# Expert stage of a vision tower: weights stationary, hidden units on partitions, slot tiles written out and scattered straight to the output

## The chip, the cores and the metric

One NeuronCore of a Trainium2 chip runs the whole kernel. The metric is the device time of one execution in microseconds. Five engines work side by side: PE (TensorE, with its weight loads shown as PEld), DVE (VectorE), ACT (ScalarE), POOL (GpSimd) and SP (SyncE, which here only issues DMAs). Each has its own queue of instructions, and they wait for one another on semaphores.

## The reference

The input is 8 images of 256 x 256. Three stages follow: a wavelet gate of the images and a class token, which leaves 8 x 257 rows of 256 numbers; four layers of attention and feed-forward, added to the rows; and a mixture of experts, added again. The change is in the last one:

```python
# xf: [2056, 256], the normalized rows. 4 groups of 2 experts.
macro = sigmoid(xf @ macro_w)              # [T, 4]: the best group is taken
micro = sigmoid(einsum('td,gde->tge', xf, micro_w))
micro = micro / (micro.sum(-1) + 1e-9)     # both experts of the group are used
w = (one_hot(best) * m / (m + 1e-9))[:, :, None] * micro      # [T, 8]
gate = silu(einsum('td,edf->tef', xf, gate_w))                # f = 512
up = einsum('td,edf->tef', xf, up_w)
out = einsum('te,tef,efd->td', w, gate * up, down_w)
h = h + out
```

## The kernel before

The program is three stages one behind the other: `token_stage`, `attention_stage` (a loop over layers and images) and `expert_stage`. All matmuls are made of fp16 halves: a number is split into a high half and a low half, and three terms (high x high, high x low, low x high) are summed; `TERMS` lists them as (half of the weights, half of the rows): (0,0), (0,1), (1,0).

`expert_stage` begins by loading the residual rows (`y_rows`), normalizing them (`xn_rows`), transposing them and computing the router's scores. VectorE then works out for each row its group and its `slot`: rows of one group lie together, padded to whole tiles of 128, which makes 20 slot tiles (`SLOT_TILES`) for 2056 rows. GpSimd scatters the 17 tiles of rows (256 numbers and 2 expert shares, `ROW` = 258) into `xs_dram` with indirect DMAs (line 1675). A zero fill of `xs_dram` and the loads of all expert weights (`we_sb`) run ahead of that on SyncE's queue.

Then the tile loop. For each slot tile, SyncE loads it (`xs`, two buffers), TensorE transposes it (line 1913), ScalarE and VectorE split it into halves (`xt_slots`). `gate_up` (line 1923) multiplies for each of the two experts with the rows stationary and the weights moving, 512 columns at a time, so the hidden values come out with rows on partitions. ScalarE applies silu (line 1709), VectorE multiplies gate, up and the expert's share (line 1832), TensorE transposes the result (`transpose_hidden`, line 1930), ScalarE and VectorE split it (lines 1713, 1837), and `down` (line 1939) multiplies it with the down weights, 256 columns, adding both experts in one bank. VectorE scales it into `ys` (line 1854), and SyncE stores it to `ys_dram`.

Which experts a tile uses is data: TensorE reads the group of a tile from memory into a register (line 1907) and addresses the weights by it, `we[:, bass.ds(g * E_K + k, 1), ...]`. The order of work on each engine is written by hand in the `tile` functions, two tiles a trip of a hardware loop (`slot_tiles`), 18 tiles in the loop and 2 behind it; the semaphore values for which an engine waits are computed in registers (`At`). Gate and up of one expert are issued ahead of the transposes and the down of the other.

Behind the loop GpSimd waits for all stores of `ys_dram` and gathers each row back by its slot with 17 indirect DMAs (line 1682), VectorE adds it to the residual rows (line 1863), and SyncE stores the output.

Of the kernel before, what the change touches and what calls it, by code (L numbers as in the profile page):

```python
# [18 lines left out]
F32 = mybir.dt.float32  # L19
# [25 lines left out]
ROW = D + E_K  # L45
# [19 lines left out]
def const_arrays():  # L65
# [22 lines left out]
    return {"c_lo_row": -lo_row, "c_upper": upper, "c_steps": steps, "c_row_on": row_on, "c_rT": rT, "c_hmask": hmask, "c_sel": sel, "c_ident": np.eye(P, dtype=np.float32)}  # L88
# [1436 lines left out]
def expert_stage(nc, io, keep):  # L1525
# [6 lines left out]
    with ExitStack() as ctx:  # L1532
# [10 lines left out]
        y = sb("y_rows", [P, NT, D])  # L1543
        xn = sb("xn_rows", [P, NT, ROW])
        back = xn
# [28 lines left out]
        xs = sb("xs", [P, 2, ROW])  # L1574
# [9 lines left out]
        scattered, out_done = map(sem, ("scattered", "out_done"))  # L1584
        gathered = [sem(f"gathered{i}") for i in range(B + 1)]
        xs_in, ys_out = [sem("xs_in0"), sem("xs_in1")], [sem("ys_out0"), sem("ys_out1")]
# [5 lines left out]
        x_done, x_hi, x_lo, down_done, y_ok, added = map(sem, ("x_done", "x_hi", "x_lo", "down_done", "y_ok", "added"))  # L1592
        per_expert = lambda n: [sem(f"{n}{k}") for k in range(E_K)]
        gu_done, silu_ok, h_ok, t_done, hid_hi, hid_lo = map(per_expert, ("gu_done", "silu_ok", "h_ok", "ht_done", "hid_hi", "hid_lo"))
        TERMS = ((0, 0), (0, 1), (1, 0))
        GATE, UP, DOWN = 0, 1024 // SPLIT, 2048 // SPLIT
        ZEROS = 4
# [11 lines left out]
        def slot_tiles(eng, tile):  # L1609

            with eng.Fori(0, SLOT_TILES // 2 - 1) as i:
                for parity in range(2):
                    tile(At(eng, eng.snap(i * 2 + parity)), parity, False)
            for parity in range(2):
                tile(At(eng, SLOT_TILES - 2 + parity), parity, parity == 1)

        @block.sync
        def _(sp):
            count = sp.alloc_register("sp_count3")
# [5 lines left out]
            sp.dma_start(row_on[:, :], io["c_row_on"]).then_inc(rw_in, 16)  # L1625
            sp.wait_ge(zero_ok, ZEROS)
# [5 lines left out]
            def hold(signal, n):  # L1632

                if not isinstance(n, int):
                    sp.reg_mov(count, n)
                    n = count
                sp.wait_ge(zero_ok, ZEROS)
                sp.wait_ge(signal, n)

            def load(j, parity):  # L1640
                sp.dma_start(xs[:, parity, :], io["xs"][bass.ds(j * P, P), :]).then_inc(xs_in[parity], 16)

            def tile(at, parity, last):
                if not isinstance(at.g, int):

                    hold(x_done, at(1, 1))
                    hold(h_ok[1], at(1, 1))
                    load(at(1, 2), parity)
                hold(y_ok, at(1, 1))
                sp.dma_start(io["ys"][bass.ds(at(P, 0), P), :], ys[:, parity, :]).then_inc(ys_out[parity], 16)  # L1650

            sp.wait_ge(scattered, 16 * NT)
            for j in range(2):
                load(j, j)
            slot_tiles(sp, tile)
            for b in range(B):
                sp.wait_ge(added, QT * (b + 1))
                sp.dma_start(io["out"][b, 1:S, :].rearrange("(j p) d -> p j d", p=P), y[:, QT * b:QT * b + QT, :]).then_inc(out_done, 16)
            sp.wait_ge(added, NT)
            sp.dma_start(io["out"][:, 0, :], y[0:B, NT - 1, :]).then_inc(out_done, 16)  # L1660
            sp.wait_ge(out_done, 16 * (B + 1))

        @block.gpsimd
        def _(pool):
            pool.memset(mv[:, :, :], 1.0).then_inc(zero_ok, 1)
            pool.memset(s_[:, :, :], 0.0).then_inc(zero_ok, 1)
            pool.memset(zero[:, :], 0.0).then_inc(zero_ok, 1)
            pool.memset(ones_h[:, :], 1.0).then_inc(zero_ok, 1)

            pool.wait_ge(zeros_in, 16)  # L1670
            pool.wait_ge(slot_ok, 1)
# [5 lines left out]
            pool.wait_ge(scattered, 16 * NT)  # L1677
            for i in range(2):
                pool.wait_ge(ys_out[i], 16 * SLOT_TILES // 2)
            for t in range(NT):  # L1680
                r = rows(t)
                pool.indirect_dma_start(back[0:r, t, 0:D], None, io["ys"], bass.IndirectOffsetOnAxis(slot[0:r, t:t + 1], 0)).then_inc(gathered[t // QT], 16)  # L1682

        @block.scalar
        def _(act):
# [16 lines left out]
            def rows_hi(at, parity):  # L1702
                act.wait_ge(x_done, at(1, 1))
                act.activation(xt[:, parity, 0, :, :].rearrange("p k s -> p (k s)"), bank[7][:, 0:D], ACT.Copy).then_inc(x_hi, 1)

            def silu(at, k):
                act.wait_ge(gu_done[k], at(1, 1))
                act.wait_ge(h_ok[k], at(1, 0))
                act.activation(gs[:, k, :], bank[2 * k][:, :], ACT.Silu, scale=1.0 / WS).then_inc(silu_ok[k], 1)  # L1709

            def hidden_hi(at, k):
                act.wait_ge(t_done[k], at(1, 1))
                act.activation(hid[:, k, 0, :], bank[4 + k][:, :], ACT.Copy).then_inc(hid_hi[k], 1)

            def tile(at, parity, last):
                silu(at, 1)
                hidden_hi(at, 0)
                if not last:
                    silu(At(act, at.g + 1), 0)
                hidden_hi(at, 1)  # L1720
                if not isinstance(at.g, int):
                    rows_hi(At(act, at.g + 2), parity)

            for j in range(2):
                rows_hi(At(act, j), j)
            silu(At(act, 0), 0)
            slot_tiles(act, tile)

        @block.vector
        def _(v):  # L1730
# [9 lines left out]
            v.wait_ge(rw_in, 16 * 4)  # L1740
# [3 lines left out]
            step(v.tensor_copy(upper_h[:, :], upper[:, :]))  # L1744
            v.wait_ge(h0_in, 16 * 5)
# [77 lines left out]
            def rows_lo(at, parity):  # L1823
                v.wait_ge(x_hi, at(1, 1))
                v.tensor_tensor(xt[:, parity, 1, :, :].rearrange("p k s -> p (k s)"), bank[7][:, 0:D],
                                xt[:, parity, 0, :, :].rearrange("p k s -> p (k s)"), ALU.subtract).then_inc(x_lo, 1)

            def hidden(at, parity, k):

                v.wait_ge(silu_ok[k], at(1, 1))  # L1830
                v.wait_ge(t_done[k], at(1, 0))
                v.scalar_tensor_tensor(hf[:, k, :], bank[2 * k + 1][:, :], xs[:, parity, D + k:D + k + 1], gs[:, k, :],  # L1832
                                       ALU.mult, ALU.mult).then_inc(h_ok[k], 1)

            def hidden_lo(at, k):
                v.wait_ge(hid_hi[k], at(1, 1))
                v.tensor_tensor(hid[:, k, 1, :], bank[4 + k][:, :], hid[:, k, 0, :], ALU.subtract).then_inc(hid_lo[k], 1)  # L1837

            def tile(at, parity, last):
                hidden(at, parity, 1)  # L1840
                hidden_lo(at, 0)
                if not last:
                    hidden(At(v, at.g + 1), 1 - parity, 0)
                hidden_lo(at, 1)
                if not isinstance(at.g, int):
                    rows_lo(At(v, at.g + 2), parity)
                if isinstance(at.g, int):
                    stored = 16 * (at.g // 2)
                else:

                    stored = at(8, -8 * parity)
                v.wait_ge(ys_out[parity], stored)
                v.wait_ge(down_done, at(1, 1))
                v.tensor_scalar(ys[:, parity, :], bank[6][:, 0:D], 1.0 / (WS * WS), None, ALU.mult).then_inc(y_ok, 1)

            for j in range(2):
                rows_lo(At(v, j), j)
            hidden(At(v, 0), 0, 0)
            slot_tiles(v, tile)
            for t in range(NT):  # L1860
                r = rows(t)
                v.wait_ge(gathered[t // QT], 16 * (QT if t < NT - 1 else 1))
                v.tensor_tensor(y[0:r, t, :], y[0:r, t, :], back[0:r, t, 0:D], ALU.add).then_inc(added, 1)

        @block.tensor
        def _(pe):
# [49 lines left out]
            def gate_up(at, parity, k, g):  # L1916
                if k == 0:
                    pe.wait_ge(x_lo, at(1, 1))
# [135 lines left out]
```

## Time and profile before

| | |
|---|---|
| median of 3 runs | 2742.26 us (2740.16 to 2742.55) |
| the profiled execution | 2745.39 us, of which the span of instructions is 2743.6 |
| mean granted clock of TensorE | 0.952 |
| busy, share of the span | PE 81%, DVE 66%, ACT 59%, POOL 43% |
| token stage | to about 147 us |
| attention stage | to about 2430 us |
| expert stage | the last 314 us, of which the tile loop is 2524.9 to 2715.4 |

### The profile page before, as it was taken

How to read it: one execution, taken by the hardware profiler on the slowest of the kernel's cores; microseconds unless marked ns; L12 is line 12 of the kernel's file. 1: busy time of each engine (PE TensorE's matmuls, PEld its weight loads, DVE VectorE, ACT ScalarE, POOL GpSimd, SP SyncE). 2: the span in 40 equal slices, each digit the busy share in tenths (PEclk: the TensorE clock that was granted, in tenths of full speed). 3: DMA queues.
4: the chain of work that ended last, by engine and by line, in shares of the span. 5: the costliest groups of instructions: out<-in, count | busy, mean ns of one | idle time of the engine just before them, and what ended most of it. 6: DMA issues, size and time to landing. Idle time of an engine off the chain costs nothing. (4 is left out here: it accounts for less than half of the span.)

```text
span 2743.6 us, 61300 instructions
## 1 busy us (share of the span) xinstructions
PE 2226.3 (81%) x19212; PEld 1642.7 (60%) x19213; DVE 1816.4 (66%) x5470; ACT 1611.9 (59%) x5053; POOL 1188.4 (43%) x2202
## 2 busy tenths in 40 slices
PE   0159988899888989988988988898888889733995
PEld 0136666666666666666666666666666666522663
DVE  8727777777667777776677777776767677643333
ACT  2137766666566766766666666666666666611221
POOL 3035545554455555555455555444555455102002
PEclk9589999999999999999999999999999999965998
DMA  5333333345634333445443333454433333065002
GB/s 168 92 108 102 92 91 91 91 106 137 164 102 101 91 91 91 107 118 132 130 104 96 92 92 94 125 131 133 107 91 92 91 91 93 27 165 161 27 29 77
DMA packets 386322, 282.99 MB, mean 103 GB/s; under 512 B 44880, under 2 KB 360392, under 8 KB 385376
## 3 DMA queue, kind: packets, MB, share of 16 engines
q1 hardware_dynamic: 379552, 262.37, 37.1%
q10 hardware_dynamic: 4864, 12.68, 1.3%
q0 software_dynamic: 1600, 4.23, 0.5%
q8 instruction: 147, 2.41, 0.4%
q14 instruction: 159, 1.30, 0.1%
HBM read 120.30 MB, written 57.82 MB: 65 GB/s over the span
## 5 line engine op out<-in xcount | busy, mean ns | idle before, releaser
L1241 ACT ACTIVATE E<-E,nb 128x257 f32<-128x257 f32 x1024 | 512.1, 507 | 38.6 <-DVE nb L1409 38.4
L962 PE MATMUL bk<-hin,w_sb 128*128 128x257 f16 x3072 | 424.4, 274 | 19.2 <-ACT rel L1179 7.8
L1409 DVE CUSTOM_DVE_ANT_0 E<-bk,cb 128x257 f32<-128x257 f32 x1024 | 390.5, 419 | 69.0 <-PE bk L1055 68.2
L1371 DVE TENSOR_TENSOR pt<-bk,pt 128x512 f16<-128x512 f32 x512 | 354.2, 692 | 64.1 <-ACT pt L1228 57.8
L1010 PE MATMUL bk<-ident,E 128*128 128x128 f32 x2048 | 322.9, 280 | 85.3 <-ACT E L1241 61.5
L962 PEld LDWEIGHTS bk<-hin,w_sb 128*128 128x128 f16 x3072 | 294.9, 97 | 74.7 <-ACT rel L1179 12.5
L1010 PEld LDWEIGHTS bk<-ident,E 128*128 128x128 f32 x2048 | 221.8, 141 | 164.9 <-ACT E L1241 151.5
L1228 ACT ACTIVATE pt<-bk 128x512 f16<-128x512 f32 x512 | 305.9, 597 | 6.2 <-PE bk L1010 6.2
L914 POOL TENSOR_SCALAR wf<-wf 128x256 f32<-128x256 f32 x216 | 93.0, 431 | 455.6 <-DMA wf<-in_w_dram 285.3
L858 POOL TENSOR_SCALAR rq<-rel 128x257 f16<-128x257 f32 x256 | 104.7, 409 | 404.1 <-ACT rel L1179 403.7
L1054 PE MATMUL bk<-kh,qs 128*128 128x257 f16 x1024 | 254.8, 275 | 11.6 <-DMA kl<-rk 11.2
L1155 PE MATMUL bk<-hres,w_sb 128*128 128x257 f16 x1536 | 195.7, 280 | 75.9 <-DVE hres L1483 41.7
L1055 PE MATMUL bk<-kl,qs 128*128 128x257 f16 x1024 | 254.5, 275 | 0.0
L1022 PE MATMUL bk<-pt,vs 128*64 128x257 f16 x3072 | 227.3, 285 | 24.5 <-DVE x L1455 24.3
L1155 PEld LDWEIGHTS bk<-hres,w_sb 128*128 128x128 f16 x1536 | 142.0, 99 | 136.2 <-DVE hres L1483 57.3
L1241 ACT ACTIVATION_READ_ACCUMULATOR E<-E,nb 128x1 f32 x1024 | 203.1, 198 | 0.0
L1022 PEld LDWEIGHTS bk<-pt,vs 128*64 128x64 f16 x3072 | 154.1, 112 | 80.9 <-DVE x L1455 52.0
L1164 PE MATMUL bk<-pt,w_sb 128*128 128x257 f16 x1536 | 185.0, 274 | 17.4 <-DVE pt L1495 15.7
L922 POOL TENSOR_TENSOR wh<-wf,wh 128x256 f16<-128x256 f32 x264 | 182.0, 690 | 22.1
L1134 PE MATMUL bk<-o,w_sb 128*128 128x257 f16 x1536 | 180.7, 273 | 0.1
L860 POOL TENSOR_TENSOR rk<-rel,rk 128x257 f16<-128x257 f32 x256 | 169.5, 662 | 21.3
L860 POOL TENSOR_TENSOR rq<-rel,rq 128x257 f16<-128x257 f32 x256 | 168.3, 658 | 21.3
(270 smaller groups left out, 4381.4 us busy)
## 6 DMA issues: line engine op xcount, KB each, us to landing
qs<-rq SPq DMA_DIRECT2D x256, 128.5 KB, 3.5
kh<-rk SPq DMA_DIRECT2D x256, 128.5 KB, 3.3
kl<-rk SPq DMA_DIRECT2D x256, 128.5 KB, 3.5
wf<-in_w_dram SPq DMA_DIRECT2D x168, 128.0 KB, 2.7
w_split_dram<-wh SPq DMA_DIRECT2D x168, 128.0 KB, 2.2
w_sb<-w_split_dram SPq DMA_DIRECT2D x18, 1024.0 KB, 7.5
wf<-in_we_dram SPq DMA_DIRECT2D x96, 128.0 KB, 2.4
we_split_dram<-wh SPq DMA_DIRECT2D x96, 128.0 KB, 1.7
```

Source lines behind the costliest of these rows:

```text
L860: pool.tensor_tensor(dst[:, 1, j % NP, :], rel[:, s % 2, :], dst[:, 0, j % NP, :], ALU.subtract).then_inc(proj_lo, 1)
L962: r = mm(bank[4 + s % 2][:, 0:S], wcol(a, C_QKV, k, 3 * HD, chunk_at(s)), hin[:, m, k, :], start=i == 0, stop=i == 5)
L1010: r = pe.transpose(bank[2 + h % 2][:, (kt * QT + qt) * P:(kt * QT + qt + 1) * P], E[:, h % 2, qt, kt * P:(kt + 1) * P], ident[:, :])
L1022: mm(o[DH * s_:DH * (s_ + 1), 0:S], vs[:, a, kt, h * DH:(h + 1) * DH], pt[:, h, m, kt, :], start=kt + i == 0, stop=False)
L1054: mm(bank[qt][:, 0:S], q, kh[:, h, :], start=True, stop=False)
L1055: mm(bank[qt][:, 0:S], q, kl[:, h, :], start=False, stop=True).then_inc(s_done, 1)
L1155: r = mm(bank[FB[j % 3]][:, 0:S], wcol(a, C_1, k, DF, j), hmid[:, m, k, :], start=i == 0, stop=i == 5)
L1164: r = mm(bank[4 + m_][:, 0:S], wcol(a, C_2, c, D, m_), hid[:, m, c, :], start=c + i == 0, stop=(c == FC - 1 and i == 2))
L1228: act.activation(pt[:, h, 0, :, 0:IMG], bank[2 + h % 2][:, :].rearrange("p (k s) -> p k s", k=QT), ACT.Copy).then_inc(p_hi, 1)
L1241: act.activation(E[:, h % 2, qt, :], E[:, h % 2, qt, :], ACT.Exp, bias=nb[:, 2 * h + qt:2 * h + qt + 1], scale=-1.0, accum_out=sums[:, qt, ...
L1371: v.tensor_tensor(pt[:, h, 1, :, 0:IMG], bank[2 + h % 2][:, :].rearrange("p (k s) -> p k s", k=QT), pt[:, h, 0, :, 0:IMG], ALU.subtract).t ...
L1409: v.tensor_tensor_reduce(E[:, h % 2, qt, :], bank[qt][:, 0:S], cb[:, h, :], -SCORE, 3e38, ALU.add, ALU.min, nb[:, 2 * h + qt:2 * h + qt + ...
```

## The change

The tile loop is written out: no hardware loop, and all waits are on constants. Work is counted in 40 units, one expert of one tile each. `gate_up` makes the weights the stationary operand, in pieces of 128 hidden units, and the transposed rows the moving one (128 columns), so the hidden units come out on partitions; the transposes of the hidden values go. The expert's share is no longer multiplied into the hidden values: `down` leaves the two experts in two halves of a bank, and `finish` multiplies each by its share and adds the residual. For that a slot row carries three things more: the row's place in the output (`HOME`), a zero, and the residual row (`REST`), so that `ROW` grows from 258 to 514 numbers; slots that hold no row have a place beyond the output. GpSimd scatters each finished tile to the output, where places beyond it are dropped; `ys_dram`, the gathers and the additions behind the loop go. `xs` has four buffers instead of two.

```diff
-ROW = D + E_K
+UNITS = SLOT_TILES * E_K
+HOME, REST = D + E_K, D + E_K + 2
+ROW = REST + D
+XB = 4
...
-        y = sb("y_rows", [P, NT, D])
+        y = xn[:, :, REST:ROW]
...
+            sp.dma_start(homes[:, :], io["c_home"]).then_inc(rw_in, 16)
...
+            for j in range(SLOT_TILES):
+                if j >= XB:
+                    sp.wait_ge(y_ok, j - XB + 1)
+                load(j)
...
+            for j in range(SLOT_TILES):
+                pool.wait_ge(place_ok, j + 1)
+                pool.wait_ge(y_ok, j + 1)
+                pool.indirect_dma_start(io["out"].rearrange("b s d -> (b s) d"), bass.IndirectOffsetOnAxis(home[:, j % 2, :], 0),
+                                        ys[:, j % 2, :], None, bounds_check=TOKENS - 1, oob_is_err=False).then_inc(out_done[j % 2], 16)
...
+            for u in range(UNITS):
+                act.wait_ge(gu_done, u + 1)
+                if u >= 2:
+                    act.wait_ge(h_ok, u - 1)
+                act.activation(gs[:, u % 2, :], bank[2 * (u % 3)][:, :], ACT.Silu, scale=1.0 / WS).then_inc(silu_ok, 1)
+                act.wait_ge(h_ok, u + 1)
+                if u >= 2:
+                    act.wait_ge(down_done, u - 1)
+                act.activation(hid[:, u % 2, 0, :], hf[:, u % 2, :], ACT.Copy).then_inc(hid_hi, 1)
+                if u % 2 == 0 and u // 2 + 1 < SLOT_TILES:
+                    rows_hi(u // 2 + 1)
...
+            v.tensor_copy(xn[:, :, HOME], homes[:, :]).then_inc(home_ok, 1)
...
+            step(v.tensor_scalar(share[:, :, :, :], share[:, :, :, :], 1.0 / (WS * WS), None, ALU.mult))
...
+            def finish(j):
+                if j >= 2:
+                    v.wait_ge(out_done[j % 2], 16 * (j // 2))
+                v.tensor_copy(home[:, j % 2, :], xs[:, j % XB, HOME:HOME + 1]).then_inc(place_ok, 1)
+                v.wait_ge(down_done, 2 * j + 2)
+                v.scalar_tensor_tensor(ys[:, j % 2, :], bank[6][:, 0:D], xs[:, j % XB, D:D + 1], xs[:, j % XB, REST:ROW],
+                                       ALU.mult, ALU.add).then_inc(y_half, 1)
+                v.wait_ge(y_half, j + 1)
+                v.scalar_tensor_tensor(ys[:, j % 2, :], bank[6][:, D:2 * D], xs[:, j % XB, D + 1:D + 2], ys[:, j % 2, :],
+                                       ALU.mult, ALU.add).then_inc(y_ok, 1)
...
+            for u in range(UNITS):
+                v.wait_ge(silu_ok, u + 1)
+                v.tensor_tensor(hf[:, u % 2, :], bank[2 * (u % 3) + 1][:, :], gs[:, u % 2, :], ALU.mult).then_inc(h_ok, 1)
+                v.wait_ge(hid_hi, u + 1)
+                v.tensor_tensor(hid[:, u % 2, 1, :], hf[:, u % 2, :], hid[:, u % 2, 0, :], ALU.subtract).then_inc(hid_lo, 1)
+                if u % 2 == 0 and u // 2 + 1 < SLOT_TILES:
+                    rows_lo(u // 2 + 1)
+                if u % 2 and u >= 3:
+                    finish((u - 3) // 2)
+            finish(SLOT_TILES - 1)
...
+            def choose(j):
+                pe.reg_mov(of_tile[j % 3], pe.value_load(group[0:1, j:j + 1], min_val=0, max_val=E_G - 1))
+            def expert(u):
+                return pe.snap(of_tile[u // 2 % 3], min_val=0, max_val=E_G - 1) * E_K + u % 2
...
-                for first, bk in ((GATE, 2 * k), (UP, 2 * k + 1)):
-                    for i, (q, (a, m)) in enumerate((q, t) for q in range(KC) for t in TERMS):
-                        w = we[:, bass.ds(g * E_K + k, 1), first + q * FCH:first + (q + 1) * FCH, a, :]
-                        r = mm(bank[bk][:, :], xt[:, parity, m, q, :], w.rearrange("p e j c -> p (e j) c"), start=i == 0, stop=i == 5)
-                r.then_inc(gu_done[k], 1)
+                e = expert(u)
+                for first, bk in ((GATE, 2 * (u % 3)), (UP, 2 * (u % 3) + 1)):
+                    for f in range(EFC):
+                        for i, (q, (a, m)) in enumerate((q, t) for q in range(KC) for t in TERMS):
+                            w = we[:, bass.ds(e, 1), first + q * FCH + f // 2, a, f % 2 * P:f % 2 * P + P]
+                            r = mm(bank[bk][:, f * P:(f + 1) * P], w.rearrange("p e c -> p (e c)"), xt[:, j % 2, m, q, :], start=i == 0, stop=i == 5)
+                r.then_inc(gu_done, 1)
...
-            def transpose_hidden(at, k):
...
+            for u in range(UNITS):
+                gate_up(u)
+                if u >= 2:
+                    down(u - 2)
+                if u % 2 == 0 and u // 2 + 1 < SLOT_TILES:
+                    choose(u // 2 + 1)
+                    transpose_rows(u // 2 + 1)
+            for u in range(UNITS - 2, UNITS):
+                down(u)
```

## Rows read from the trace of the kernel before

**Rows 1.** Chain before the tile loop: start us, us, what.

```profile
2516.61 0.96 POOL xs_dram L1675
...
2517.88 1.98 DMA xs_dram<-xn_rows,slot
...
2519.88 1.99 DMA xs<-xs_dram
...
2522.12 0.67 PE ex L1913 x2
...
2524.90 5.20 PE ex L1923 x13
```

**Rows 2.** Timeline behind the tile loop: start, us, engine, what, idle before.

```profile
2715.45 0.43 DVE L1854 TENSOR_SCALAR ys<-ex 128x256 f32<-128x256 f32 x1 [1.73 <-PE ex L1939]
...
2718.55 1.01 POOL L1682 DMA_INDIRECT xn_rows<-ys_dram,slot  x1 [199.80 <-DMA ys_dram<-ys]
...
2741.75 0.31 SPq L1660 DMA_DIRECT2D out_dram<-y_rows  x1
```

**Rows 3.** Two slot tiles as a window: busy us (and instructions), clock, DMA.

```profile
2563.40:2582.10 18.70, 18.27 (x117) 11.51 (x116) 7.09 (x12) 5.11 (x10) 0.00 (x0) 1.00 0.10 27
```

**Rows 4.** TensorE's timeline in one slot tile.

```profile
2557.80 2.75 PE L1923 MATMUL ex<-we_sb,xt_slots 128*128 x12
2560.39 0.60 PE L1930 MATMUL ex<-ident,hidden_f 128*128 128x128 f32 x4
...
2563.86 1.47 PE L1939 MATMUL ex<-we_sb,hidden 128*128 x12
...
2565.74 1.48 PE L1939 MATMUL ex<-we_sb,hidden 128*128 x12 [0.20 <-DVE hidden L1837]
```

**Rows 5.** Line 1923 whole: durations in ns (min/median/max), first and last start.

```profile
L1923 PEldq FUSED_REGOPS  x320: 46/46/79, 2524.8 to 2708.1; - x160
```

**Rows 6.** Line 1939, windows 2562.79 to 2563.51 and 2562.80 to 2563.50.

```profile
L1939 PEldq FUSED_REGOPS  x7: 46/46/46, 2562.8 to 2563.5; - x7
...
L1939 PEldq FUSED_REGOPS  x5: 46/46/46, 2562.9 to 2563.4; - x5
```

**Rows 7.** Line 1939, window 2562 to 2564.

```profile
L1939 PEldq FUSED_REGOPS  x8: 46/46/60, 2562.6 to 2563.5; - x8
```

**Rows 8.** Lines 1907 and 1919: what TensorE's queue does beside matmuls.

```profile
L1907 PEldq FUSED_REGOPS  x38: 42/151/165, 2522.7 to 2691.5; - x38
L1907 PEldq TENSOR_LOAD <-group x20: 297/300/492, 2522.1 to 2691.1; - x20
...
L1919 PEldq EVENT_SEMAPHORE  x20: 51/51/51, 2524.7 to 2699.3; - x20
```

**Rows 9.** Groups by line, 2525 to 2712: busy, mean ns, idle before.

```profile
L1832 DVE SCALAR_TENSOR_TENSOR hidden_f<-ex,xs,gate_silu 128x512 f32<-128x512 f32 x40 | 30.0, 751 | 92.6 <-ACT gate_silu L1709 92.6
L1837 DVE TENSOR_TENSOR hidden<-ex,hidden 128x512 f16<-128x512 f32 x39 | 26.6, 681 | 0.0
...
L1709 ACT ACTIVATE gate_silu<-ex 128x512 f32<-128x512 f32 x40 | 23.9, 597 | 120.8 <-PE ex L1923 120.8
L1713 ACT ACTIVATE hidden<-ex 128x512 f16<-128x512 f32 x39 | 23.1, 591 | 0.0
```

**Rows 10.** Timeline: a DMA issue of SyncE and one step of VectorE.

```profile
2446.43 0.43 SPq L1625 DMA_DIRECT2D row_on<-in_c_row_on_dram  x1
...
2492.86 0.18 DVE L1809 TENSOR_SCALAR route_val<-route_top 128x17 f32<-128x17 f32 x1 [0.16 <-DVE group L1806]
```

**Rows 11.** DMA issues, 2430 to 2744: count, KB, us to landing.

```profile
xs_dram<-zero_row SPq DMA_DIRECT2D x1, 2580.0 KB, 12.4
```

**Rows 12.** TensorE's timeline in the router's matmuls.

```profile
2477.52 3.81 PE L1894 MATMUL ex<-rw,xT_cols 128*128 128x12 f16 x136 [1.54 <-DVE xT_cols L1761]
```

**Rows 13.** Windows in the attention stage, columns as in rows 3.

```profile
2181.30:2184.70 3.40, 1.77 (x22) 1.12 (x22) 1.73 (x5) 1.60 (x5) 2.15 (x4) 1.00 0.40 89
2184.70:2188.10 3.40, 3.40 (x48) 2.16 (x46) 2.01 (x6) 1.85 (x6) 0.00 (x0) 1.00 0.80 170
```

More of the change, by code:

```diff
@@ L87, in const_arrays @@
     row_on = (p[:, None] < B).astype(np.float32)
-    return {"c_lo_row": -lo_row, "c_upper": upper, "c_steps": steps, "c_row_on": row_on, "c_rT": rT, "c_hmask": hmask, "c_sel": sel, "c_ident": np.eye(P, dtype=np.float32)}
+    home = np.zeros((P, NT), np.float32)
+    for t in range(NT - 1):
+        home[:, t] = t // QT * S + 1 + t % QT * P + p
+    home[:, NT - 1] = p * S
+    return {"c_lo_row": -lo_row, "c_upper": upper, "c_steps": steps, "c_row_on": row_on, "c_home": home, "c_rT": rT, "c_hmask": hmask, "c_sel": sel, "c_ident": np.eye(P, dtype=np.float32)}
 def token_stage(nc, io, keep):
@@ L1542, in expert_stage @@
         ha = sb("ha", [P, B, 2, KC, S], F16)
-        y = sb("y_rows", [P, NT, D])
         xn = sb("xn_rows", [P, NT, ROW])
-        back = xn
+        y = xn[:, :, REST:ROW]
+        homes = sb("homes", [P, NT])
         xT = sb("xT_cols", [P, 2, KC, TOKENS], F16)
@@ L1583, in expert_stage @@
         ha_in, h0_in, rw_in, we_in, zeros_in = map(sem, ("ha_in", "h0_in3", "rw_in", "we_in", "zeros_in"))
-        scattered, out_done = map(sem, ("scattered", "out_done"))
-        gathered = [sem(f"gathered{i}") for i in range(B + 1)]
-        xs_in, ys_out = [sem("xs_in0"), sem("xs_in1")], [sem("ys_out0"), sem("ys_out1")]
+        scattered = sem("scattered")
+        out_done = [sem("out_done0"), sem("out_done1")]
+        xs_in = [sem(f"xs_in{i}") for i in range(XB)]
         zero_ok, identh_ok, res_done, h1_ok, var_ok, y0_ok, ln_ok, xn_ok = map(sem, (
@@ L1591, in expert_stage @@
         eq_ok, rank_done, slot_ok, weights_ok = map(sem, ("eq_ok", "rank_done", "slot_ok", "weights_ok"))
-        x_done, x_hi, x_lo, down_done, y_ok, added = map(sem, ("x_done", "x_hi", "x_lo", "down_done", "y_ok", "added"))
-        per_expert = lambda n: [sem(f"{n}{k}") for k in range(E_K)]
-        gu_done, silu_ok, h_ok, t_done, hid_hi, hid_lo = map(per_expert, ("gu_done", "silu_ok", "h_ok", "ht_done", "hid_hi", "hid_lo"))
+        x_done, x_hi, x_lo, gu_done, silu_ok, h_ok, hid_hi, hid_lo, down_done = map(sem, (
+            "x_done", "x_hi", "x_lo", "gu_done", "silu_ok", "h_ok", "hid_hi", "hid_lo", "down_done"))
+        place_ok, y_half, y_ok, home_ok, zeros_set = map(sem, ("place_ok", "y_half", "y_ok", "home_ok", "zeros_set"))
         TERMS = ((0, 0), (0, 1), (1, 0))
         GATE, UP, DOWN = 0, 1024 // SPLIT, 2048 // SPLIT
-        ZEROS = 4
+        ZEROS = 5
         FCH = E_F // SPLIT
@@ L1630, in _, with load @@
                              io["we_split"][e * E_CHUNKS:(e + 1) * E_CHUNKS].rearrange("j p t c -> p j (t c)")).then_inc(we_in, 16)
[L1632 to L1650, printed above, removed]
-            sp.wait_ge(scattered, 16 * NT)
[L1653 to L1661, printed above, removed]
+            def load(j):
+                sp.dma_start(xs[:, j % XB, :], io["xs"][j * P:(j + 1) * P, :]).then_inc(xs_in[j % XB], 16)
+            sp.wait_ge(scattered, 16 * NT)
+            for j in range(SLOT_TILES):
+                if j >= XB:
+                    sp.wait_ge(y_ok, j - XB + 1)
+                load(j)
+            for i in range(2):
+                sp.wait_ge(out_done[i], 16 * SLOT_TILES // 2)
         @block.gpsimd
@@ L1666, in _ @@
             pool.memset(s_[:, :, :], 0.0).then_inc(zero_ok, 1)
-            pool.memset(zero[:, :], 0.0).then_inc(zero_ok, 1)
+            pool.memset(zero[:, :], 0.0).then_inc(zeros_set, 1)
+            pool.wait_ge(zeros_set, 1)
+            pool.memset(zero[:, HOME:HOME + 1], float(2 * TOKENS)).then_inc(zero_ok, 1)
+            pool.memset(xn[:, :, HOME + 1:REST], 0.0).then_inc(zero_ok, 1)
             pool.memset(ones_h[:, :], 1.0).then_inc(zero_ok, 1)
             pool.wait_ge(zeros_in, 16)
+            pool.wait_ge(zero_ok, ZEROS)
+            pool.wait_ge(home_ok, 1)
             pool.wait_ge(slot_ok, 1)
@@ L1675, in _ @@
                 pool.indirect_dma_start(io["xs"], bass.IndirectOffsetOnAxis(slot[0:r, t:t + 1], 0), xn[0:r, t, :], None).then_inc(scattered, 16)
[L1677 to L1682, printed above, removed]
+            for j in range(SLOT_TILES):
[3 more added lines that the diff above has]
+                                        ys[:, j % 2, :], None, bounds_check=TOKENS - 1, oob_is_err=False).then_inc(out_done[j % 2], 16)
         @block.scalar
@@ L1700, in _, with rows_hi @@
             nc.scalar.preload_act_table(ACT.Silu)
[L1702 to L1727, printed above, removed]
+            def rows_hi(j):
+                act.wait_ge(x_done, j + 1)
+                act.activation(xt[:, j % 2, 0, :, :].rearrange("p k s -> p (k s)"), bank[7][:, j % 2 * D:j % 2 * D + D], ACT.Copy).then_inc(x_hi, 1)
+            rows_hi(0)
+            for u in range(UNITS):
[9 more added lines that the diff above has]
+                    rows_hi(u // 2 + 1)
         @block.vector
@@ L1835, in hidden_lo @@
[L1835 to L1863, printed above, removed]
+            def rows_lo(j):
+                v.wait_ge(x_hi, j + 1)
+                v.tensor_tensor(xt[:, j % 2, 1, :, :].rearrange("p k s -> p (k s)"), bank[7][:, j % 2 * D:j % 2 * D + D],
+                                xt[:, j % 2, 0, :, :].rearrange("p k s -> p (k s)"), ALU.subtract).then_inc(x_lo, 1)
@@ L1901, in _ @@
             mm(bank[3][:, 0:NT * E_G], ones_h[:, :], flat, start=True, stop=True).then_inc(rank_done, 1)
-            of_tile = [pe.alloc_register("group_even"), pe.alloc_register("group_odd")]
-            def chosen(j):
-                return pe.value_load(group[0:1, bass.ds(j, 1)] if not isinstance(j, int) else group[0:1, j:j + 1], min_val=0, max_val=E_G - 1)
-            def transpose_rows(at, parity, loads):
-                pe.wait_ge(xs_in[parity], loads)
-                pe.wait_ge(x_lo, at(1, 0))
+            of_tile = [pe.alloc_register(f"group_of{i}") for i in range(3)]
@@ L1926, in transpose_hidden @@
-            def transpose_hidden(at, k):
-                pe.wait_ge(h_ok[k], at(1, 1))
-                pe.wait_ge(hid_lo[k], at(1, 0))
-                for f in range(EFC):
-                    r = pe.transpose(bank[4 + k][:, f * P:(f + 1) * P], hf[:, k, f * P:(f + 1) * P], ident[:, :])
-                r.then_inc(t_done[k], 1)
-            def down(at, k, g):
-                pe.wait_ge(hid_lo[k], at(1, 1))
-                if k == 0:
-                    pe.wait_ge(y_ok, at(1, 0))
-                for i, (f, (a, m)) in enumerate((f, t) for f in range(EFC) for t in TERMS):
-                    w = we[:, bass.ds(g * E_K + k, 1), DOWN + f, a, :].rearrange("p e c -> p (e c)")
-                    r = mm(bank[6][:, 0:D], hid[:, k, m, f * P:(f + 1) * P], w, start=k + i == 0, stop=(k == E_K - 1 and i == EFC * 3 - 1))
-                if k == E_K - 1:
-                    r.then_inc(down_done, 1)
@@ L1943, in tile, with gate_up @@
-            def tile(at, parity, last):
-                g = pe.snap(of_tile[parity], min_val=0, max_val=E_G - 1)
-                ahead = not isinstance(at.g, int)
-                gate_up(at, parity, 1, g)
-                transpose_hidden(at, 0)
-                if not last:
-                    at1 = At(pe, at.g + 1)
-                    gate_up(at1, 1 - parity, 0, pe.snap(of_tile[1 - parity], min_val=0, max_val=E_G - 1))
-                if ahead:
-                    at2 = At(pe, at.g + 2)
-                    g2 = chosen(at(1, 2))
-                transpose_hidden(at, 1)
-                down(at, 0, g)
-                if ahead:
-                    transpose_rows(at2, parity, at(8, 32 - 8 * parity))
-                down(at, 1, g)
-                if ahead:
-                    pe.reg_mov(of_tile[parity], g2)
+            def gate_up(u):
+                j = u // 2
+                if u % 2 == 0:
+                    pe.wait_ge(x_lo, j + 1)
+                if u >= 3:
+                    pe.wait_ge(h_ok, u - 2)
+                e = expert(u)
[5 more added lines that the diff above has]
+                r.then_inc(gu_done, 1)
@@ new lines, in down @@
+            def down(u):
+                j, k = divmod(u, 2)
+                pe.wait_ge(hid_lo, u + 1)
+                if k == 0 and j:
+                    pe.wait_ge(y_ok, j)
+                e = expert(u)
+                for i, (f, (a, m)) in enumerate((f, t) for f in range(EFC) for t in TERMS):
+                    w = we[:, bass.ds(e, 1), DOWN + f, a, :].rearrange("p e c -> p (e c)")
+                    r = mm(bank[6][:, k * D:(k + 1) * D], hid[:, u % 2, m, f * P:(f + 1) * P], w, start=i == 0, stop=i == EFC * 3 - 1)
+                r.then_inc(down_done, 1)
@@ L1962, in _ @@
             pe.wait_ge(we_in, 16 * E_N)
             pe.wait_ge(slot_ok, 1)
-            for j in range(2):
-                transpose_rows(At(pe, j), j, 16)
-                pe.reg_mov(of_tile[j], chosen(j))
-            gate_up(At(pe, 0), 0, 0, pe.snap(of_tile[0], min_val=0, max_val=E_G - 1))
-            slot_tiles(pe, tile)
+            choose(0)
+            transpose_rows(0)
+            for u in range(UNITS):
[5 more added lines that the diff above has]
+                    transpose_rows(u // 2 + 1)
```

33 lines of the change are left out of this document (9 added, 24 removed).

## The prediction, made before the changed kernel was run

> **What bounds the kernel now.** I read the page first (who is busy when), then windows and the chain of waits of the last 300 us, the only part the diff touches, and last TensorE's own queue, because the change multiplies its instructions. The expert stage runs from about 2430 us to 2743.6. Its chain is: loads and routing, seventeen scatters that GpSimd issues 1.27 us apart (2516.61 to 2517.88), the last one's landing and load of the first slot tile, two transposes, the first gate/up matmul at 2524.90 [rows 1]; twenty slot tiles until the last `ys` at 2715.45; then a store, seventeen gathers and the output [rows 2]. That is 190.6 us for the tiles and 28.2 us behind them.
>
> In the tile loop a window of two tiles is 18.7 us long and TensorE is busy for 18.3 of them at a granted clock of 1.00 [rows 3]: a tile is 9.35 us and TensorE bounds it. Its order of work shows the price of each piece [rows 4]: twelve 512-column gate/up matmuls take 2.59 us (216 ns each, 0.42 ns per column), four fp32 transposes 0.44 us (110 ns each), twelve 256-column down matmuls 1.31 us (109 ns each). Per tile 24 + 24 + 8 + 2 such instructions give 5.18 + 2.62 + 0.88 + 0.22 = 8.9 us, and the rest is a wait of 0.2 us and small gaps. VectorE and ScalarE need 7.1 and 5.1 us in two tiles [rows 3], so they are far from the bound.
>
> What that view hides is TensorE's sequencer. The expert's weights are addressed by a register, and line 1923 issues 320 register instructions (FUSED_REGOPS) for its 480 matmuls: two for every three, since two of three terms use the same weights [rows 5]. Line 1939 repeats that with 8 for the 12 matmuls of a group [rows 7]. In one down group seven of them lie in a window of 0.76 us counted to the end of its edges, and only five when each edge is moved in by 10 ns [rows 6]. A row is counted where it overlaps the window and the first lasts 46 ns, so the six gaps sum to 0.75 to 0.77 us: **124 to 128 ns from one to the next**. This is with one or with two matmuls between them, so the matmuls themselves pass at no visible price. All eight of that group span 0.9 us, 129 ns a gap [rows 7]. They ran a microsecond ahead of their matmuls (2562.6 against 2563.86 [rows 4, 7]), so this is the sequencer's own pace and not TensorE's. Today it costs nothing: 32 register instructions per tile are 4.1 us beneath 8.9 us of matmuls.
>
> **The change, part by part.**
>
> *Gate/up with the weights stationary.* Instead of 12 matmuls of 512 columns there are 48 of 128 columns per expert and tile. The columns are the same, so the array needs the same 2.6 us (48 x 54 ns). But the weights now come in 128x128 pieces: 2 (gate, up) x 4 pieces x 2 chunks x 2 halves (hi, lo) = 32 distinct addresses, again two per three matmuls. With the 8 of the down projection that is 40 register instructions a unit (one expert of one tile), 80 a tile, where there were 32. At 127 ns (between the 124 to 128 of the bracket and the 129 of a whole group) 80 are 10.16 us. To that come, in the sequencer: reading the tile's group, 0.70 us (a load of 0.30, a register instruction of 0.15, an assertion, and the 78 ns that lie between 46 ns of work and the 124 ns step, three or four times [rows 8]); three waits that stand as instructions of their own, 51 ns and the same gap, 0.39 us at most, I take 0.32; and 15 ns more on the first register instruction of four groups. Sum 11.25 us a tile.
>
> *The array in the same tile.* 96 x 54 ns + 24 x 109 ns + 2 x 110 ns = 8.0 us, the eight transposes of the hidden rows (0.88 us) being gone. So the sequencer (11.25) takes the bound from the array (8.0), and the saved transposes are worth nothing. ScalarE's two passes (0.60 + 0.59 us [rows 9]) and VectorE's two (0.75 and 0.68) a unit stay beneath 5.6 us; the software pipeline runs two units deep, so the down of unit u-2 finds its hidden ready.
>
> *Static waits instead of counters in a loop.* They remove per tile two or three register instructions and every second tile a branch. These are not among the 11.25 us and were hidden before; nothing is gained.
>
> *Loop in sum.* Twenty tiles x 11.25 = 225, less the group and transposes that the last tile doesn't issue (0.8) and the three last downs (3 x 1.03), 221.1 us to the end of the last gate/up. Then it drains: silu 0.60, product 0.7, hi 0.59, lo 0.68 and hops, then two 0.43-us passes that finish tile 18, on which the next down waits: 4.0 us; two downs of 1.35. That is 227.8 + 0.2 for the array's lag = 228.0 against 190.6: **+37.4 us**. At the start the clock is lower (13 matmuls of 512 columns took 5.20 us, 400 ns each [rows 1], so 100 ns for 128 columns), where 48 matmuls take 4.8 us against 4.1 of sequencing; this lag is caught up within the next unit.
>
> *Output scattered straight.* The tail loses the store of `ys`, sixteen of seventeen gathers, the additions and the stores. What stays after the last down: two dependent passes of VectorE (2 x 0.45), hops 0.4, one indirect DMA issued in 1.01 us [rows 2], a landing (2.0 us as in [rows 1]) and 0.3 to end: 4.6 us against 28.2, **-23.6 us**. The other nineteen scatters cost GpSimd 1 us each every 11 us and lie under the loop; if VectorE waited for one of them, that would show as `out_done` waits.
>
> *Wider rows in front.* One more DMA ahead of the routing constants delays their landing, on which VectorE waits, by an issue of 0.43 us [rows 10]. A scaling of the shares and a copy of the homes are 0.18 us each [rows 10] with their gaps 0.4. Rows of 2056 bytes instead of 1032: scatters are paced by GpSimd's issue as long as twice the bytes still fit in 1.27 us; the last landing and the first load move twice the bytes, +0.5 each as an estimate from 1.98 and 1.99 us that hold a fixed part (0 to 2 each). The zero fill grows by 2.6 MB ahead of the expert weights; they come about 9 us later (2580 KB took 12.4 us [rows 11]) and end near 2504, still ahead of 2519. On the other side only one transpose stands before the first gate/up: 2522.12 to 2524.90 shrinks by 0.9. Sum **+0.9 us** (0 to +4).
>
> **Total**: 0.9 + 37.4 - 23.6 = +14.7. The profiled execution took 2745.39 us, 1.8 over its span and 3.1 over the median of the runs shown (2742.26). I add the difference to the median: 2757. From 2743.6 the span should go to 2758.3.
>
> The decision hangs on one number. The loop may grow by 22.7 us before the kernel gets slower, and 1600 register instructions pass, so the break-even is 127 - 14.7/1.6 = 118 ns a step. The bracket says at least 124, which still gives +10.
>
> **Rivals.**
> A. *The register instructions do not pace it* (fewer of them are issued, or they overlap). Then the array binds: 8.0 us a tile, loop 163 us, total 0.9 - 27.8 - 23.6 = -50: **2692**. For it: in every row of before they are hidden. Against it: 124 ns holds for every neighbouring pair in [rows 6], and 32 distinct addresses a unit follow from the code. It decides below 118 ns a step. Chance 0.07.
> B. *The pair of weight load and 128-column matmul has a floor of its own.* A router stretch of before has 136 pairs with 128x128 weights in 3.81 us, 28 ns a pair [rows 12], so loading weights can't cost more than that; with 54 ns of columns no floor above is visible. The Trainium skill ("TensorE: Matmul & The Clock Gate", Back-to-back issue gap) gives about 81 ns for a sustained pair at 128 columns. By that rule the array would need 96 x 81 + 2620 + 220 ns = 10.6 us a tile, an estimate that remains under the sequencer's 11.25 and alters the result only if A holds too. As a mechanism of this kernel, weight loads that are not hidden, it would bind at about 10.6 us a tile: loop 214.8, total +1.5: **2744**. Chance 0.04.
> C. *A register instruction for each matmul* (the weight load no longer shares the address): 120 a tile, 15.2 + 1.1 = 16.3 us, loop about 330: **2857**. Against it is 320 for 480 in [rows 5]. Chance 0.05.
> D. *The clock falls*, since the array would work 8.0 of 11.25 us (71%). At 1.2 GHz the array's 8.0 us are 16.0, the loop some 320, up to **2849** if it stayed. Against it: at 2181.3 us, with TensorE busy 1.77 of 3.40 us, the clock stayed at 1.00 through the next stretch [rows 13]. Chance 0.06.
>
> **How the numbers follow.** Main case 0.78, centre 2757. Its own bounds: 124 ns gives -4.8 us; 135 ns (a few steps of a group with a wait are longer) +13; the front +3; the drain and tail +-2: 2748 to 2775, and it can spread a little past either end. The range 2744 to 2784 holds nearly all of it and B, 0.8 in all, and leaves A, C and most of D out. A difference under 0.2% (5.5 us) can't be told from no change here. Slower by more: the main case less 0.02, with C and D: 0.87. Within: B and that 0.02: 0.06. Faster: A, 0.07.
>
> **What would show it.** In the profile after: 1600 FUSED_REGOPS for the two weight lines, 124 to 130 ns apart without a break; TensorE's array with idle time put down to issue between gate/up matmuls, at clock 1.00; a tile every 11.0 to 11.5 us; nobody waiting on `out_done`; end some 5 us after the last down; first gate/up near 2526. I am wrong if the steps are under 118 ns or fewer than 40 a unit (then it is faster), if a matmul follows another at 81 ns with the sequencer ahead (B), or if the clock row shows halves inside the loop (D).

## The result and the profile after

| | before | after |
|---|---|---|
| median | 2742.41 us (2740.16 to 2746.22) | 2771.37 us (2769.45 to 2773.75) |
| ratio after / before | | 1.0105, 95% interval 1.0087 to 1.0122 |
| span of the profiled execution | 2743.6 us | 2769.2 us |
| first gate/up to the end of the last down | 190.6 us | 241.1 us |
| from there to the end | 28.2 us | 6.2 us |

The kernel is 29 us slower. The forecast was 2757 with a range of 2744 to 2784. The direction and the places are right, but the change is nearly twice the forecast one (+29.0 for +14.7 us): the loop is longer than forecast.

The chain of waits of the kernel after, ahead of the tile loop (start us, us, what), against [rows 1]:

```profile
2515.41 2.15 DMA xs_dram<-xn_rows,slot
2517.57 2.59 DMA xs<-xs_dram
2520.21 0.70 PE ex L1883 x2
...
2521.94 4.99 PE ex L1897 x48
```

From the start of the stage's first load (2427.03 after, 2429.53 before) to the first gate/up it takes 94.9 us, before 95.4. The wider rows cost 0.2 us in the landing and 0.6 us in the load. Only one tile is transposed ahead of the loop instead of two, and that gives 1.25 us back: from the landed load to the first gate/up it is 1.78 us, where it was 3.03.

The same chain behind the last gate/up, against [rows 2]:

```profile
2755.95 0.64 ACT hidden L1701
...
2756.61 0.69 DVE hidden L1823
...
2757.36 0.40 DVE ys L1812
...
2757.79 0.50 DVE ys L1815
...
2758.55 4.46 PE ex L1908 x24
...
2763.04 0.50 DVE ys L1812
...
2763.56 0.50 DVE ys L1815
...
2764.17 0.51 issue
2764.68 1.21 POOLq L1541
```

The gathers, additions and stores are gone. Two things are to be seen: TensorE stood idle for 2.7 us before the last 24 down matmuls, and those took 4.46 us, 186 ns each on average instead of 109.

Windows of the kernel after (busy us and instructions of PE, PEld, DVE, ACT, POOL; clock; DMA), against [rows 3]:

```profile
2600.00:2622.00 22.00, 21.09 (x226) 16.68 (x224) 8.09 (x16) 5.67 (x10) 1.97 (x2) 1.00 0.12 39
2758.50:2763.10 4.60, 4.45 (x24) 3.11 (x24) 0.06 (x1) 0.00 (x0) 0.98 (x1) 0.63 0.03 6
```

TensorE shows 21.09 of 22 us busy in the loop, nearly as full as before. That number misleads: a lone matmul is shown for its whole passage (227 ns), while in `static_all` below matmuls of the same shape follow one another every 56 ns. The weight-load number beside it (PEld) does tell the two apart: 16.68 of 22 us here, 76%, and 38.46 of 40 us, 96%, in the same matmuls of `static_all`.

The clock of the last 4.6 us was 0.63 on average. It was still 1.00 in the pause ahead of them:

```profile
2755.90:2758.50 2.60, 0.00 (x0) 0.00 (x0) 1.69 (x5) 0.63 (x1) 0.00 (x0) 1.00 0.00 0
```

Shorter windows show 0.50 from 2758.7 to 2761.7 and 1.00 from 2762.2 on, so about two thirds of these matmuls ran at 1.2 GHz, and the rest at 2.4. The register instructions aren't the reason: `static_all`, which has none, shows the same pause of 2.6 us and the same 4.46 us behind it.

What TensorE's queue does, by line (durations in ns, first and last start), against [rows 5] and [rows 7]:

```profile
L1876 PEldq FUSED_REGOPS  x80: 73/78/88, 2521.8 to 2759.6; - x80
...
L1897 PE MATMUL ex<-xt_slots,we_sb x1920: 219/227/314, 2521.9 to 2754.1; 128*128 128x128 f16 x192
L1897 PEldq FUSED_REGOPS  x1240: 46/46/46, 2522.0 to 2754.0; - x178
...
L1908 PEldq FUSED_REGOPS  x280: 46/46/46, 2535.5 to 2760.6; - x140
L1908 PEldq ALU_OP  x20: 32/32/42, 2541.8 to 2759.7; - x20
```

1240 + 280 + 80 = 1600 register instructions, as counted ahead (the 80 are the first of each group, which also takes the expert's register), and 20 single ALU operations that were not counted ahead. Their pace is in this row of line 1897, window 2598.00 to 2600.85: the first starts at 2598.04, and the 22nd at 2600.7.

```profile
L1897 PEldq FUSED_REGOPS  x22: 46/46/46, 2598.0 to 2600.7; - x22
```

21 gaps in 2.67 us are 127 ns each. No engine waits for a scatter. GpSimd waits for VectorE, and what TensorE still waits for in the loop, apart from the end, is "issue": nothing that the profile shows but its own queue (engine, line, waited for, us in total, times, longest; window 2530 to 2752):

```profile
POOL out_dram L1667 <- DVE ys L1815: 215.2, 18, 30.4
...
PEld ex L1883 <- issue: 10.2, 18, 0.7
...
PEld ex L1897 <- issue: 3.2, 17, 0.2
```

### The profile page after: what moved, and what is told of

Read it like the earlier page. It is cut to its first block and busy times, and to the rows that moved or that the text cites. A ratio compares the mean times of both kernels' runs of the same rounds, so it can differ in the third digit from the quotient of the medians.

```text
span 2769.2 us, 64395 instructions
## 1 busy us (share of the span) xinstructions
PE 2269.3 (82%) x20492; PEld 1709.4 (62%) x20492; DVE 1821.4 (66%) x5495; ACT 1616.7 (58%) x5053; POOL 1193.9 (43%) x2207
## 3 DMA queue, kind: packets, MB, share of 16 engines
q14 instruction: 160, 1.31, 0.1%
## 5 line engine op out<-in xcount | busy, mean ns | idle before, releaser
L1164 PEld LDWEIGHTS bk<-hres,w_sb 128*128 128x128 f16 x1536 | 141.7, 99 | 134.6 <-DVE hres L1492 57.7
```

What stands on the lines that cost most here:

```text
L1164: r = mm(bank[FB[j % 3]][:, 0:S], wcol(a, C_1, k, DF, j), hmid[:, m, k, :], start=i == 0, stop=i == 5)
```

## The experiments

Seven kernels were run, each beside runs of the kernel before on the same chip. The times below are medians, and the difference is taken to the median of before in the same session (2744.94 us for `static_all`, `static_down`, `terms_apart` and `rows_stationary`, 2745.13 for the others; 2742.41 in the session of the result). On that scale the kernel after is +29.0.

| kernel | us | to before | ratio, 95% interval |
|---|---|---|---|
| static_all | 2703.39 | -41.6 | 0.9838 to 0.9871 |
| static_down | 2734.37 | -10.6 | 0.9953 to 0.9976 |
| terms_apart | 2773.54 | +28.6 | 1.0080 to 1.0115 |
| address_each | 3044.23 | +299.1 | 1.1062 to 1.1099 |
| before_static | 2741.71 | -3.4 | 0.9975 to 0.9994 |
| rows_stationary | 2721.61 | -23.3 | 0.9909 to 0.9942 |
| transpose_between | 2712.35 | -32.8 | 0.9853 to 0.9887 |

**static_all: take the registers away.**

```diff
-                return pe.snap(of_tile[u // 2 % 3], min_val=0, max_val=E_G - 1) * E_K + u % 2
+                return u // 2 % 4 * E_K + u % 2
...
-                            w = we[:, bass.ds(e, 1), first + ...]
+                            w = we[:, e:e + 1, first + ...]
```

> The kernel after, but the experts of a tile are constants ((u // 2) % 4 picks the group), so the weights have fixed addresses and the 1600 register instructions of the loop are gone; the rows are multiplied with the wrong experts. Everything else, the 2400 matmuls and weight loads included, stays. Theory S (the sequencer's register instructions pace the loop): the array binds at 8.0 us a tile instead of 11.8, the loop shrinks by about 75 us, time 2695 (2688 to 2708), 128-column matmuls about 54 ns apart. Rival W (the pair of weight load and 128-column matmul has a floor of its own near 81 ns): 10.6 us a tile, about 2747. Rival F (fetching the written-out code paces it): close to 2771, since only one instruction in four goes.

Measured: 2703.39 us, 70.6 less than the kernel after on the common scale. The chain of waits in its loop (start us, us, what):

```profile
2572.31 2.68 PE ex L1897 x48
2574.99 1.31 PE ex L1908 x12
2576.30 2.68 PE ex L1897 x48
2578.98 1.36 PE ex L1908 x12
2580.34 0.22 PE ex L1883 x2
2580.55 2.68 PE ex L1897 x48
```

A tile is 8.24 us (2572.31 to 2580.55), 48 gate/up matmuls 2.68 us, 56 ns each. So the array's need had been sized about right (8.0), no floor of 81 ns shows in this stream (W falls), and code written out runs at the array's pace once it holds no register instructions (F falls as a bound of its own). The 70.6 us are not the whole price of 1600 register instructions, since below 8.24 us a tile the array binds.

**static_down: take a fifth of them away.** The same edit in `down` alone.

> The kernel after with constant experts in the down projection alone (wrong down weights for most tiles); gate and up keep the register. 64 register instructions a tile instead of 80. Theory S: 320 fewer at 124 to 132 ns each, -40 to -42 us: 2730. Rivals W and F: no more than a few us of change, 2765 to 2771.

Measured: 2734.37 us, 39.6 less than the kernel after. For 340 fewer instructions in that queue (320 and the 20 ALU operations) that is 116 ns each, a little less than a step. That the difference is array time which now shows (a static down group takes 1.31 us in the chain of waits) is argued, not measured apart. S holds.

**terms_apart: more of them, by the order of terms.**

```diff
-        TERMS = ((0, 0), (0, 1), (1, 0))
+        TERMS = ((0, 0), (1, 0), (0, 1))
```

> The kernel after with the expert stage's three terms in the order (0,0), (1,0), (0,1) instead of (0,0), (0,1), (1,0): the same matmuls and sums, but neighbours no longer use the same weights, so each matmul needs an address of its own and there are 120 register instructions a tile instead of 80. Theory S: 800 more at 124 to 132 ns, +99 to +106 us: 2873. Rival W: the matmuls are the same, 2771. Rival F: one instruction in eight is added, at most +25 us.

Measured: 2773.54 us, the time of the kernel after. Neither theory is hit by that, because the dose was not given: the count of line 1897 is the same.

```profile
L1897 PEldq FUSED_REGOPS  x1240: 46/46/46, 2525.6 to 2757.7; - x178
```

A computed address is kept and used again when another one lay between, not only by a neighbour. The order of the three terms is free.

**address_each: more of them, by force.**

```diff
-                e = expert(u)
...
-                            w = we[:, bass.ds(e, 1), first + ...]
+                            w = we[:, bass.ds(expert(u), 1), first + ...]
```

> The kernel after with the expert's register taken anew for every matmul of gate, up and down, so that no computed address can be kept for the next one: 120 register instructions a tile instead of 80, the same matmuls, the same results. (Reordering the terms had left the count of register instructions at 80 a tile, so it had not set the dose.) Theory S: 800 more at 124 to 132 ns, +99 to +106 us: 2873. Theory W (the matmuls and weight loads pace the loop): 2771. If addresses are kept across takings, the count in the profile stays and so does the time.

Measured: 3044.23 us. It moved far more than forecast, and the queue says why (lines 1876 and 1896, then windows as above):

```profile
L1876 PEldq FUSED_REGOPS  x2400: 62/73/83, 2526.3 to 3036.2; - x185
...
L1896 PEldq ALU_OP  x920: 32/32/42, 2535.0 to 3025.5; - x184
```

```profile
2600.00:2640.00 40.00, 38.85 (x197) 20.82 (x196) 5.76 (x11) 4.22 (x8) 1.97 (x2) 0.63 0.08 21
...
2900.00:2940.00 40.00, 39.18 (x202) 21.32 (x200) 7.83 (x16) 4.95 (x10) 1.97 (x2) 0.63 0.08 21
```

2400 register instructions that last 73 instead of 46 ns, and 920 ALU operations in gate/up and 240 in down: 3560 for 1620. The time is 270 us above the kernel after, 139 ns for each added instruction, a mean over two kinds. The matmuls are the same 2400, and all take their weights by a register in both kernels; so it is the instructions that cost time, and not the kind of address. They set the time at this dose too. The size of the forecast (+99 to +106 us) was wrong because the dose was.

The lower clock (0.63) can't be what spaced the matmuls here. One came every 203 ns (197 in 40 us, of which 36 were of 256 columns), while at the head of the loop of the kernel after, at a clock of 0.54, 48 matmuls of 128 columns took 4.99 us, 104 ns each. What the clock added to the 270 us was not measured apart.

**before_static: take them away where they are hidden.**

```diff
-                        w = we[:, bass.ds(g * E_K + k, 1), first + q * FCH:first + (q + 1) * FCH, a, :]
+                        w = we[:, k:k + 1, first + q * FCH:first + (q + 1) * FCH, a, :]
```

> The kernel before with constant experts (0 and 1) in gate, up and down, so 640 register instructions of its tile loop go; it multiplies most rows with the wrong experts. Theory S says that they are hidden beneath 216-ns matmuls there: a tile stays at 9.35 us or loses at most the 0.2 us wait, 2738 to 2742. A rival that says register instructions cost time wherever they stand: 640 x 0.124 = 79 us less, 2665.

Measured: 2741.71 us, 3.4 less than before (ratio 0.9985), 0.17 us a tile, about the wait of 0.2 us in [rows 4]. The trace of before shows that wait (window 2525 to 2712; 3.5 us of it lie between 2530 and 2700), and the trace of before_static has no wait of TensorE between 2530 and 2700:

```profile
PE ex L1939 <- DVE hidden L1837: 3.9, 19, 0.4
```

640 register instructions cost 3.4 us beneath 216-ns matmuls and would cost 79 if they paced anything.

**rows_stationary: the rest of the change alone.** The changed kernel with gate/up as before:

```diff
-                            w = we[:, bass.ds(e, 1), first + q * FCH + f // 2, a, f % 2 * P:f % 2 * P + P]
-                            r = mm(bank[bk][:, f * P:(f + 1) * P], w.rearrange("p e c -> p (e c)"), xt[:, j % 2, m, q, :], ...)
+                        w = we[:, bass.ds(g * E_K + k, 1), first + q * FCH:first + (q + 1) * FCH, a, :]
+                        r = mm(bank[bk][:, :], xt[:, j % 2, m, q, :], w.rearrange("p e j c -> p (e j) c"), ...)
...
+            def transpose_hidden(j, k):
```

> The kernel after (written out, wide slot rows with residual and place, each tile scattered straight to the output, constant waits), but gate and up as in the kernel before: rows stationary, weights moving 512 columns, hidden rows transposed, the share multiplied into the hidden rows, one pass for the output. 32 register instructions a tile. Theory S with the tail's gain as its own term: the loop as before (190.5 us), tail some 22 us shorter than before, front within 1 us: 2720 (2716 to 2726). Rival: the wide rows, the scatters or the written-out code lengthen the loop by themselves, then it comes out above 2730.

Measured: 2721.61 us, 23.3 less than before. One tile of it in the chain of waits, from one gate/up of the second expert to the next:

```profile
2564.53 2.59 PE ex L1907 x12
2567.12 0.44 PE ex L1915 x4
2567.56 2.60 PE ex L1907 x12
2570.18 0.61 ACT gate_silu L1697
2570.82 0.75 DVE hidden_f L1819
2571.57 0.61 DVE hidden L1824
2572.43 1.47 PE ex L1925 x12
2573.90 2.59 PE ex L1907 x12
```

The tile is 9.37 us (2564.53 to 2573.90), as in the kernel before, and from the first gate/up to the end of the last down it is 190 us for 190.6. So wide rows, scatters under the loop and code written out lengthen nothing here, and the shorter tail (5.6 us, where it was 28.2) is a gain that stands by itself.

**transpose_between: take the wait of that chain away.** Between 2570.18 and 2572.43 the path runs over silu, product and split.

```diff
                 hidden_hi(j, 0)
+                hidden_hi(j, 1)
                 if j + 1 < SLOT_TILES:
                     silu(j + 1, 0)
-                hidden_hi(j, 1)
...
                 for first, bk in ((GATE, 2 * k), (UP, 2 * k + 1)):
+                    if first == UP:
+                        between()
...
                 if j + 1 < SLOT_TILES:
-                    gate_up(j + 1, 0)
+                    gate_up(j + 1, 0, lambda: transpose_hidden(j, 1))
...
-                transpose_hidden(j, 1)
```

VectorE's `hidden_lo(j, 1)` moves in the same way.

> rows_stationary with the transposes of the second expert's hidden rows moved between the gate and the up half of the next tile's first unit, and the two passes that split them ahead of that unit's silu on ScalarE and VectorE. The 0.5 us for which the second down waits on the low half in each tile should go: 20 x 0.45 = -9 us, 2713. Rival: the transposes now wait for the hidden product, whose chain has only 1.7 us from the end of the unit before; then the wait moves and nothing is gained, 2720.

Measured: 2712.35 us, 9.5 less than rows_stationary on the common scale, and TensorE is busy without a gap:

```profile
2600.00:2640.00 40.00, 40.00 (x257) 25.57 (x256) 16.21 (x31) 11.73 (x22) 4.92 (x5) 1.00 0.17 48
```

This is the fastest version that still picks the experts by the data, 32.8 us faster than the kernel before and 61.8 faster than the changed one.

## Why the prediction came out as it did

- **The mechanism** was right: the register instructions ahead of the stationary weights pace the loop. Taking them away gives 70.6 us back (static_all), a fifth of them 39.6 (static_down); where they stand beneath long matmuls they cost nearly nothing (before_static).
- **The array's term** (8.0 us a tile) measured 8.24.
- **The sequencer's term** (11.25 us a tile, measured 11.8) was too small. From 2521.94 to the end of the last gate/up it took 232.4 us, forecast 221.1. Less nineteen readings of the group (0.75 us each by their starts; forecast 0.70) and some 55 waits of 0.11, 212 us are left for 1576 register instructions: 134.6 ns a step where I took 127. That is +12 us and the term that was mis-sized. Two things are in it, by the starts in the queue. First, the 1440 steps inside groups have a median of 124 ns, which is what the bracket had said, but a mean of 131.7. In the loop of before the mean of such steps is 130 (561 of them, one above 400 ns left out), so the one group of [rows 6] and [rows 7] was a poor sample, and most of this part could have been read ahead. Second, the first register instruction of each group, which also takes the expert's register, lasts 73 to 88 ns and is followed only after some 160, and the 20 ALU operations add about 125 each: together some 5 us, of which the forecast had 1.2 (15 ns on each of 80).
- **What stretches the steps** is open. In the written-out loop about one step in eight is longer, mostly 150 to 215 ns and 32 instructions of the queue apart, and about one in ninety is 295 ns, most of them some 250 instructions apart. The instruction queue's traffic points to the fetching of code, here for 2530 to 2750 us after, and 2530 to 2710 before:

```profile
q8 instruction: 24, 0.39, 0.7%
```

```profile
q8 instruction: 2, 0.03, 0.1%
```

  Code is fetched in the written-out loop and hardly at all in the hardware loop. The trace of rows_stationary, written out but with the matmuls of before, bears on it: 30 of its 480 steps inside groups last 190 ns or more, 46 of 1440 after, and 5 of 562 in the hardware loop of before. So the long steps come with written-out code and not with the short matmuls. That it is the fetching is argued from the regular distance; the changed tile loop was not tried as a hardware loop. By the means above (131.7 against 130 ns) it is worth no more than about 3 us here.
- **The drain** (4.0 us + two downs of 1.35) measured 8.7 instead of 6.7: the wait for `finish` of tile 18 was 4.2 us to the start of the down, but the 24 matmuls came after a pause and ran at 186 ns on average. I had priced them at the full clock.
- **The tail** gave 22.0 us, forecast 23.6. After VectorE's last pass at 2764.06 GpSimd starts its DMA only at 2764.90 (0.84 us, where 0.4 was taken for all hops). Its data have landed at 2766.98, 1.1 us after its end (forecast 2.0), but the span ends at 2769.2, behind a closing DRAIN in GpSimd's queue that is shown from 2764.7 for 4.3 us and for which the forecast had 0.3 us:

```profile
L1541 POOLq DRAIN  x1: 4298/4298/4298, 2764.7 to 2764.7; - x1
```

- **The front** was forecast at +0.9 and came out at -0.5. The forecast +0.5 each for landing and load measured +0.2 and +0.6, and the transpose less gave 1.25 instead of 0.9. The larger miss is the +0.8 for one more DMA and two steps of VectorE: from the stage's first load to the first scatter it is 67.9 us after and 67.8 before. The last constant landed no later (19.5 us after that load's start in both), and the added steps show as 0.1. The later end of the expert weights was covered, as said. The zero fill took 17.4 us for 5160 KB:

```profile
xs_dram<-zero_row SPq DMA_DIRECT2D x1, 5160.0 KB, 17.4
```

- **The rivals.** A (not paced) falls with static_all and static_down. B falls: pairs pass at 56 ns (static_all). The figure of about 81 ns from the Trainium skill ("TensorE: Matmul & The Clock Gate", Back-to-back issue gap) doesn't hold for this stream. C did not occur in the changed kernel; address_each shows what it would have cost and more. D did not occur in the loop, where the clock was 1.00; in the drain the clock did fall.
- Sum of the steps against the forecast of the span: loop and drain +50.5 (forecast +37.4), tail -22.0 (-23.6), front -0.5 (+0.9), and the profiled execution reached the stage 2.5 us earlier, which is not the change's. The misses (+13.1, +1.6, -1.4) hardly cancel: the time fell inside the range because the forecast's own upper bound, 135 ns a step for +13 us, is what came.

## What to carry to other kernels

Count what an engine's queue must do for an instruction, not only what the engine does: each new address that a register gives to a matmul's operand brings an instruction that took 124 ns at the usual pace (135 over this written-out loop, with all that belongs to a group), nearly free beneath matmuls of 512 columns (216 ns) and the bound beneath 128 (56 ns). So with weights chosen by data keep the register on the operand that makes the fewest, longest matmuls, here the moving one, even if that costs transposes. And split a change that does two things: its scatter was worth 23 us, its orientation lost 52.

## What the runs showed that had not been expected

- An address computed for one operand is kept across another: reordering the terms left 1240 register instructions in gate/up. Taking the expert's register anew for each matmul made 3560 instructions of 1620: one register instruction for each matmul (2400), as expected, but of 73 ns instead of 46, and 1160 ALU operations besides.
- The seemingly full TensorE row (21.09 of 22 us) belonged to a loop in which the array could have done the same matmuls in 70% of the time: static_all ran them in 8.24 us a tile for 11.8.
- After an idle time of 2.7 us at the end of the loop the granted clock went from 1.00 to 0.50 as the next 24 matmuls began, and they took 186 ns each on average instead of 109.
